# Two masked attention layers on eight cores: W turned by TensorE, inputs stored in blocks, keys stacked by halves

## What was changed

The transpose of W is no longer an input. TensorE transposes the high and low parts of W (32 transposes of 128x128) into PSUM, and ScalarE and VectorE copy them from there into `WT_part`. The larger part of W is loaded ahead of x, where it came after the second block; its parts are made at once. The 24 products of `warm` come ahead of the transposes, and write another bank. The projection waits once, for all of W. The inputs x, adj, W and v are laid out in HBM so that each load reads a contiguous share for each partition (8 KB for x and adj, 16 KB for v; W's two loads read columns of an 8 KB share). `stack_keys` has a parameter for half of the keys and waits only for the two pieces of that half; for the first pair the first half stands ahead of the load of v. The load of the second pair's keys waits for the last gather (`gat_done`).

```diff
-def gat_then_attention(nc, xT, x_own, adjT_in, W, WT, aT, x2T, v, out):
-    D, N = xT.shape
+def gat_then_attention(nc, xT, x_own, adjT_in, W, aT, x2T, v, out):
+    N, D = x2T.shape[1], x2T.shape[0]
...
-    xT_v = xT.rearrange("(c p) n -> p c n", p=P)
-    adj_v = adjT_in.rearrange("(t p) i -> p t i", p=P)
     x2_v = x2T.rearrange("(c p) n -> c p n", p=P)
-    v_v = v.rearrange("(t p) (c d) -> c p t d", p=P, d=P)
...
-        WT_sb = view(mask_space, at, F32, C, D)
-        at += C * D * 4
...
+        psWT = [bank[:, i, :].bitcast(F16).rearrange("p (g d) -> p g d", g=2) for i in range(C)]
...
-                    sp.dma_start(x_s[:, b % STAGES], xT_v[:, :, b * IB : (b + 1) * IB]).then_inc(x_in[b % STAGES], 16)
+                    sp.dma_start(x_s[:, b % STAGES], xT[b]).then_inc(x_in[b % STAGES], 16)
...
-                    sp.dma_start(adj_s[m % ADJS], adj_v[:, m * UT : (m + 1) * UT, :]).then_inc(adj_in[m % ADJS], 16)
+                    sp.dma_start(adj_s[m % ADJS], adjT_in[m]).then_inc(adj_in[m % ADJS], 16)
...
+                    if c == 1:
+
+                        sp.wait_ge(gat_done, MU)
                     sp.dma_start(k_s, x2_v[c]).then_inc(k_in, 16)
...
-                    sp.dma_start(v_s, v_v[c]).then_inc(v_in, 16)
-
-                def stack_keys(c):
-
-                    sp.wait_ge(k_hi, c * PIECES + PIECES)
-                    sp.wait_ge(k_lo, c * PIECES + PIECES)
-
-                    if c == 1:
+                    sp.dma_start(v_s, v[c]).then_inc(v_in, 16)
+
+                def stack_keys(c, k):
+
+                    done = c * PIECES + (k + 1) * PIECES // 2
+                    sp.wait_ge(k_hi, done)
+                    sp.wait_ge(k_lo, done)
+
+                    if c == 1 and k == 0:
                         sp.wait_ge(gat_done, MU)
-                    if c > 1:
+                    if c > 1 and k == 0:
                         sp.wait_ge(s_ready, (c - 1) * 2 * GROUPS)
-                    half = N // 2
+                    cols = slice(k * N // 2, (k + 1) * N // 2)
                     for e in range(2):
                         rows = slice(e * F, (e + 1) * F)
                         for part, upper in ((khi, 0), (klo, 1)):
-                            for k in range(2):
-                                to = slice((k ^ upper) * F, (k ^ upper) * F + F)
-                                cols = slice(k * half, (k + 1) * half)
-                                sp.dma_start(kT[c % 2][to, e, cols], part[rows, cols]).then_inc(kT_in, 16)
+                            to = slice((k ^ upper) * F, (k ^ upper) * F + F)
+                            sp.dma_start(kT[c % 2][to, e, cols], part[rows, cols]).then_inc(kT_in, 16)
 
                 def load_w(later):
                     cols = slice(HF, D) if later else slice(0, HF)
-                    sp.dma_start(Wsb[:, :, cols], W.rearrange("(c p) n -> p c n", p=P)[:, :, cols]).then_inc(w_in[later], 16)
+                    sp.dma_start(Wsb[:, :, cols], W[:, :, cols]).then_inc(w_in[later], 16)
 
                 load_w(0)
                 sp.dma_start(a_sb, aT).then_inc(a_in, 16)
-                sp.dma_start(WT_sb, WT.rearrange("(c p) n -> p c n", p=P)).then_inc(wt_in, 16)
+                load_w(1)
                 for b in range(XB):
                     load_x(b)
-                    if b == 1:
-                        load_w(1)
...
                 load_k(0)
                 load_src(6)
                 load_src(7)
+                stack_keys(0, 0)
                 load_v(0)
-                stack_keys(0)
+                stack_keys(0, 1)
                 for c in range(1, PAIRS):
                     load_k(c)
                     load_v(c)
-                    stack_keys(c)
+                    for k in range(2):
+                        stack_keys(c, k)
...
-                    if n in (0, BLOCKS):
-
-                        pe.wait_ge(w_lo, quarter + 2)
+                    if n == 0:
+
+                        pe.wait_ge(w_lo, 3)
...
-                        nc.tensor.matmul(bank[:, 0, 0:P], ident16[:], ident16[:], start=True, stop=True)
+                        nc.tensor.matmul(bank[:, WARM, 0:P], ident16[:], ident16[:], start=True, stop=True)
 
 
                 pe.wait_ge(consts, 12)
 
+                warm(24)
+                for part, made in ((0, w_hi), (1, w_lo)):
+                    pe.wait_ge(made, 2)
+                    for hc in range(C):
+                        cols = slice(0, HF) if hc == 0 else columns(hc)
+                        for c in range(C):
+                            last = nc.tensor.transpose(psWT[2 * part + hc // 2][:, hc % 2, c * P : (c + 1) * P], Wh[:, part, c, cols], ident16[:])
+                    last.then_inc(wt_turned, 1)
+                pe.wait_ge(a_split, 2)
                 pe.wait_ge(wt_hi, 1)
-                warm(24)
-                pe.wait_ge(a_split, 2)
                 pe.wait_ge(wt_lo, 1)
...
-                    if i == 1:
+                    if i == 2:
...
                 weights_high(0)
-                act.wait_ge(wt_in, 16)
-                act.activation(WT_part[:, 0], WT_sb, ACT.Copy, scale=W_UP).then_inc(wt_hi, 1)
+                weights_high(1)
+                act.wait_ge(wt_turned, 1)
+                for i in range(2):
+                    last = act.activation(WT_part[:, 0, 2 * i : 2 * i + 2], psWT[i], ACT.Copy)
+                last.then_inc(wt_hi, 1)
...
                     x_high(b)
-                    if b == 1:
-                        weights_high(1)
...
                 weights_low(0)
-                dve.wait_ge(wt_hi, 1)
-                nc.vector.scalar_tensor_tensor(WT_part[:, 1], WT_sb, W_UP, WT_part[:, 0], ALU.mult, ALU.subtract).then_inc(wt_lo, 1)
+                weights_low(1)
+                dve.wait_ge(wt_turned, 2)
+                for i in range(2):
+                    last = nc.vector.tensor_copy(WT_part[:, 1, 2 * i : 2 * i + 2], psWT[2 + i])
+                last.then_inc(wt_lo, 1)
...
                     x_low(b)
-                    if b == 1:
-                        weights_low(1)
...
+        def in_blocks(t, width):
+
+            return np.ascontiguousarray(t.reshape(-1, P, t.shape[1] // width, width).transpose(2, 1, 0, 3))
...
-            "xT": np.ascontiguousarray(turned(x).T),
+            "xT": in_blocks(turned(x).T, rows),
             "x_own": np.ascontiguousarray(x[own]),
-            "adjT": np.ascontiguousarray(turned(adj[own], 1).T),
-            "W": np.ascontiguousarray(W.transpose(1, 0, 2).reshape(W.shape[1], -1)),
-            "WT": np.ascontiguousarray(W.transpose(0, 2, 1).reshape(-1, W.shape[1])),
+            "adjT": np.ascontiguousarray(turned(adj[own], 1).T.reshape(-1, 4, P, rows).transpose(0, 2, 1, 3)),
+            "W": np.ascontiguousarray(W.transpose(1, 0, 2).reshape(-1, P, W.shape[0] * F).transpose(1, 0, 2)),
             "aT": np.ascontiguousarray(a.reshape(-1, 2, 2, F).transpose(1, 3, 0, 2).reshape(P, -1, 2)),
             "x2T"
...
-            "v": np.ascontiguousarray(turned(v)),
+            "v": np.ascontiguousarray(turned(v).reshape(-1, P, v.shape[1] // P, P).transpose(2, 1, 0, 3)),
```

More of the change, by code:

```diff
@@ L265, in gat_then_attention @@
         psH = [bank[:, b, :].rearrange("p (t d) -> p t d", t=PB) for b in (6, 7)]
+        psWT = [bank[:, i, :].bitcast(F16).rearrange("p (g d) -> p g d", g=2) for i in range(C)]
         psW = bank[:, 5, 0 : C * 2 * H].rearrange("p (c n) -> p c n", c=C)
         psX = bank[:, 4, :]
+        WARM = 4
         psT = bank[:, 5, 0 : P + H]
@@ L276, in gat_then_attention @@
         w_in = named("w_in", 2)
-        wt_in = sem("wt_in")
+        wt_turned = sem("wt_turned")
         a_in = sem("a_in")
@@ L1268, in weights_low @@
                 def weights_low(later):
-                    dve.wait_ge(w_hi, 2 * later + 1)
+                    dve.wait_ge(w_hi, later + 1)
                     cols, to = (slice(HF, D), slice(HX, DX)) if later else (slice(0, HF), slice(0, HF))
@@ L1276, in _ @@
                 weights_low(0)
-                dve.wait_ge(wt_hi, 1)
-                nc.vector.scalar_tensor_tensor(WT_part[:, 1], WT_sb, W_UP, WT_part[:, 0], ALU.mult, ALU.subtract).then_inc(wt_lo, 1)
+                weights_low(1)
[3 more added lines that the diff above has]
+                last.then_inc(wt_lo, 1)
                 x_low(0)
-                dve.wait_ge(w_hi, 2)
+                dve.wait_ge(w_hi, 3)
                 nc.vector.scalar_tensor_tensor(
```

## The computation

```python
hp = einsum('nd,hdf->hnf', x, W)                  # x 4096x512, W 8x512x64
f_src, f_dst = hp . a[:, :64], hp . a[:, 64:]
e = where(adj > 0, leaky_relu(f_src_i + f_dst_j, 0.2), -9e15)
x = layernorm(x + elu(concat_heads(softmax(e) @ hp)))
s = where(adj > 0, (x @ x2.T per head) / 8, -9e15)
x = layernorm(x + concat_heads(softmax(s) @ v))
```

## The kernel as it stood

| what | value |
|---|---|
| median of 3 runs | 554.95 us |
| the profiled execution | 559.14 us, span 557.6 us on the slowest core (cores 544.7 to 557.6) |
| PE (TensorE products) busy | 484.5 us, 87% |
| DVE (VectorE) busy | 485.7 us, 87% |
| ACT (ScalarE) busy | 418.6 us, 75% |
| DMA queue of loads | 32032 packets, 48.26 MB, 30.6% of 16 engines' span |
| one load of x, 1024 KB, issue to landing | 13.8 us |
| one load of x2T, 2048 KB | 11.3 us |
| one load of v, 2048 KB | 10.3 us |
| one load of adjT, 1024 KB | 7.5 us (into adj_space) |
| load of the transpose of W, 1024 KB | 8.2 us |
| loads of W, 256 KB and 768 KB | 3.1 us and 19.8 us |

### One profiled run, no edit

How to read it: one execution, slowest core, us unless ns; L and a number is a source line. 1 busy time by engine, 2 the same in 40 slices (tenths; PEclk the granted TensorE clock), 3 DMA queues, 4 the chain that set the end, 5 groups by cost and what they waited for, 6 DMA issues and landing times.

```text
span 557.6 us, 18209 instructions; the slowest of 8 cores (544.7 to 557.6 us)
## 1 busy us (share of the span) xinstructions
PE 484.5 (87%) x7362; PEld 384.6 (69%) x7362; DVE 485.7 (87%) x601; ACT 418.6 (75%) x538; POOL 36.1 (6%) x46
## 2 busy tenths in 40 slices
PE   1779889999999998766467999999999999999991
PEld 1679879999999997766444656666565656656551
DVE  1555899999999997999379999789997999899996
ACT  2366789999999899999249686698667976566650
POOL 2000000000000000000020003010211002020200
PEclk9789999999999999798789899999999999999997
DMA  7976863000000130029302496004650060000002
GB/s 182 290 249 165 290 216 107 5 21 2 22 22 4 34 140 22 1 79 248 133 0 80 104 237 190 2 2 108 199 149 2 1 153 2 1 1 3 2 1 75
DMA packets 32113, 49.41 MB, mean 89 GB/s; under 512 B 1304, under 2 KB 18712, under 8 KB 31520
## 3 DMA queue, kind: packets, MB, share of 16 engines
q1 hardware_dynamic: 32032, 48.26, 30.6%
HBM read 38.80 MB, written 1.06 MB: 71 GB/s over the span
## 4 chain that ended last, share of the span: by engine, by line
PE 45%; DVE 21%; issue 16%; ACT 11%; DMA 5%; DVEq 1%; SPq 1%; POOLq 0%; POOL 0%; ACTq 0%
PE bank L705 8%; PE bank L723 8%; PE bank L592 7%; PE bank L698 5%; DVE mask_space L1259 5%; ACT mask_space L855 5%; DMA mask_space<-in_xT 5%; PE bank L709 4%; PE bank L625 4%; PE bank L727 4%; PE bank L618 4%; DVE mask_space L1068 3%; ACT mask_space L932 2%; DVE mask_space L1252 2%; DVE mask_space L1082 2%
## 5 line engine op out<-in xcount | busy, mean ns | idle before, releaser
L932 ACT ACTIVATE mask_space<-bank,shift 128x1024 f32<-128x1024 f32 x128 | 142.9, 1119 | 58.5 <-PE bank L709 44.6
L1259 DVE TENSOR_TENSOR mask_space<-mask_space 128x1024 f16<-128x1024 f32 x128 | 153.4, 1228 | 15.0 <-ACT mask_space L932 9.1
L855 ACT ACTIVATE mask_space<-src_space,dst_up 128x512 fp8e4<-128x512 f32 x224 | 141.1, 713 | 0.0
L625 PE MATMUL bank<-mask_space 128*128 128x65 f16 x1408 | 124.0, 202 | 10.6 <-issue 6.4
L618 PE MATMUL bank<-mask_space 128*128 128x130 f16 x1344 | 110.2, 222 | 11.5 <-DVE mask_space L1082 7.2
L723 PE MATMUL bank<-x_hi_space,mask_space 128*128 128x129 f16 x1024 | 106.6, 221 | 8.0 <-DVE mask_space L1259 7.4
L723 PEld LDWEIGHTS bank<-x_hi_space,mask_space 128*128 128x128 bf16 x1024 | 92.1, 98 | 30.5 <-issue 19.1
L727 PE MATMUL bank<-x_hi_space,mask_space 128*128 128x65 f16 x1024 | 103.2, 193 | 0.0
L592 PE MATMUL bank<-w_space,x_hi_space 128*128 128x128 f16 (+1 forms) x1024 | 95.2, 226 | 6.5 <-DVE w_space L1281 4.1
L625 PEld LDWEIGHTS bank<-mask_space 128*128 128x128 fp8e4 x1408 | 91.1, 103 | 11.3 <-issue 11.3
L727 PEld LDWEIGHTS bank<-x_hi_space,mask_space 128*128 128x128 f16 x1024 | 90.7, 98 | 11.7 <-issue 0.3
(11 more groups left out here) (137 smaller groups left out, 535.5 us busy)
## 6 DMA issues: line engine op xcount, KB each, us to landing
mask_space<-in_xT SPq DMA_DIRECT2D x8, 1024.0 KB, 13.8
hp_space<-in_x2T SPq DMA_DIRECT2D x4, 2048.0 KB, 11.3
hp_space<-in_v SPq DMA_DIRECT2D x4, 2048.0 KB, 10.3
adj_space<-in_adjT SPq DMA_DIRECT2D x5, 1024.0 KB, 7.5
x_lo_space<-x_lo_space SPq DMA_DIRECT2D x16, 256.0 KB, 6.3
mask_space<-x_lo_space SPq DMA_DIRECT2D x16, 256.0 KB, 4.8
X<-in_adjT SPq DMA_DIRECT2D x3, 1024.0 KB, 7.3
src_space<-src_scratch SPq DMA_DIRECT2D x8, 256.0 KB, 4.0
```

What stands on the lines that cost most here:

```text
L625: last = nc.tensor.matmul(to[:, at : at + F1], rows, both[:, o, :], start=(first and o == 0), stop=(m == UNITS - 1), skip_group_check=True,)
L855: last = act.activation(steps[:, n % STEPS, t * IB : (t + 1) * IB], src_bc[:, h % 2, :], ACT.Relu, bias=dst_up[:, jt, h : h + 1], scale=ST ...
L932: act.activation(E[:, G % RING, :], psS[G % 2], ACT.Exp, bias=shift[:, h : h + 1], scale=SCALE).then_inc(e_ready, 1)
L1259: nc.vector.tensor_tensor(plo[:, G % RING, :], E[:, G % RING, :], Ehi[:, G % RING, :], ALU.subtract).then_inc(plo_done, 1)
```

## Measured

New time over old: 0.9845, so faster.

The changed kernel takes 547.78 us (median of 4 runs, 546.46 its shortest) against 555.73 us for the kernel before beside it (4 runs). The ratio is 0.9845, with a 95% interval of 0.9807 to 0.9884: faster by 1.6%, 7.9 us between the medians. In one of the four runs of the changed kernel (564.26 us), and in every run of the kernel with only the inputs in blocks, the cores of one die or another had a lower clock and took longer; ratios leave such runs out.

A forecast was written before the change was run, and what follows sets the result against it. The prediction took the head to be held by loads, then by TensorE, with the third block of x setting the products' start. It summed 554.95 - 3.6 (head) - 1.5 (end of first layer) = 549.9 us, range 545.8 to 553.6.

The forecast's parts named there:

- 3.6 us at the head: Start of the kernel: 1 MB less loaded ahead of the third block of x starts TensorE's products about 3.6 us earlier.
- 1.5 us at the end of the gathers: End of the first layer: holding the second pair's key load shortens TensorE's unexplained idle time, up to 2.7 us, counted 1.5.
- the one named first: Head: 1 MB less to load lets the third block of x land and the projection products begin about 3.6 us earlier.
- What bounds the head: Head: the third block of x landing sets when 336 gapless projection products start; 1 MB ahead costs 3.4 to 3.8 us.
- I take nothing for the longer pieces: Loads at the head: storing inputs so each load reads longer contiguous pieces was counted as no gain.
- Everything there is moved up by the same amount: After the projection VectorE has no idle time from 70 to 92 us, so the head's 3.6 us carries through there.
- The gaps and the traffic: End of first layer: if load traffic causes TensorE's 3.69 and 2.70 us gaps, holding the key load returns 1.5 us.
- The way to the other side: Between the layers: held key load stalls engines twice, adding 7.4 us less 3.6, giving 558.8 us; chance of slower 0.07.

## Looking back

### Why the prediction was right, and where it was not

The forecast was 549.9 us (545.8 to 553.6), made of 3.6 us at the head and 1.5 us at the end of the gathers. The measured time is 547.78 us, and the main cause is the one named first, with a condition that the forecast did not have: TensorE's projection is done 4.2 us earlier because x lands earlier, and this reaches the end only because the keys' traffic was moved away from the last gathers. With everything changed but the keys, the projection is done 3.9 us earlier and the kernel takes 0.9979 of the time before (0.9956 to 1.0002).

The total came out near the forecast in part by luck: a loss of 3.3 us behind the head that the forecast did not have was met by 3.2 us from stacking the keys by halves, which it put at nothing.

**What bounds the head: right for the kernel before.** The forecast said that the landing of the third block of x sets when TensorE's long row of products starts, and that 1 MB ahead of it is worth 3.4 to 3.8 us. With only W turned by TensorE, and its transpose not loaded, that block's rounding started 3.0 us earlier, and the end of the projection came 3.0 us earlier, on the mean of the cores: the mechanism, at a slightly smaller size.

**"I take nothing for the longer pieces": wrong.** With the inputs in blocks alone the rate of the loads from 8 to 26 us rose from 289 to 316 GB/s, and the projection was done 2.7 us earlier. The Trainium skill, in "DMA: Bandwidth & Descriptors", section "Why small descriptors are slow (HBM only)", states about 3 cycles of overhead for each packet beside one cycle for 32 bytes. An estimate from those figures is 3.5% between pieces of 2 and of 8 KB; the runs show the direction and a larger size, 9%. The forecast's head came out near the measured one (3.6 against 4.2 us) since the two gains, 3.0 and 2.7 us alone, do not add (3.9 to 5.0 us in the four profiles that have both). In the changed kernel the third block lands 5.5 us earlier, at 20.3 us, and is no longer waited for on seven of eight cores: the first product comes at 20.6 us, 0.4 later than before, behind W's transposes and copies, and TensorE then runs full. From 20 to 34 us the cores' TensorE issued 205 products on the mean where it had issued 145, at a mean granted clock of 0.98 of 2.4 GHz instead of 0.85; 60 products at 61 ns (288 of them took 17.68 us) are 3.7 us of the 4.2. No load of x is left in the chain that ended last, so quicker ones would win nothing there.

**"Everything there is moved up by the same amount": wrong as it stood.** This was the step that failed. With everything changed but the keys, so that the projection was done 3.9 us earlier, the stretch from the projection to the end of the gathers grew from 216.5 to 219.8 us (215.7 in a second profile of the kernel before). TensorE's unexplained gaps there grew from 4.0 to 7.3 us, and gave the head's gain back. The mean span of the cores says the same: it fell by 0.8 us over 10 runs.

**The gaps and the traffic: right in kind, too small in size.** The forecast took the gap beside the second pair's keys for traffic holding TensorE up, and counted 1.5 us of at most 2.7. The net is 2.4 us, but the part on the keys (the held load and the stacking by halves) does more: in the changed kernel it is worth 5.6 us of that stretch. Without the held load the stretch was 2.3 us longer; with the keys stacked in one piece behind the load of v it was 3.2 us longer. The forecast spoke only of the held load. Without the part on the keys the other parts lengthened the stretch by 3.3 us.

That traffic sets the length of the gaps is shown by four kernels that differ in nothing else: with less of it beside the last gathers, the gaps fell from 7.3 us to 5.2 (load held), 4.5 (stacking by halves) and 2.6 (both). Where they stand is set by TensorE's program: always 125 or 126 products apart, and 32 products further from the end once 32 transposes were added at the head. TensorE waits there for its own instructions. The traces have a DMA queue whose packets are marked as instructions, 59 or 60 of 16,384 bytes in an execution, and 125 products with 125 weight loads make 250 instructions. All 114 gaps of over 0.5 us, in nine profiles of eight cores, end 1.2 to 1.8 us after the end of such a packet. The bulk transfers delay its start: at the point with 127 products left the packet started 7.2 us after TensorE had passed the point before where the keys were left as they were, and 1.9 us after it in the changed kernel (means of the cores); the gaps there were 3.2 to 7.0 us and 0 to 1.8 us.

The Trainium skill, in "Runtime: NRT & Kernel Launch", section "Instruction fetch mechanics", says that instructions are refilled in blocks of 16 KiB, 256 instructions, by a DMA queue of the sequencer. The spacing and the size of the packets agree. The Trainium skill calls the cost of a block's boundary mostly hidden in the same section; here a single gap reached 7.0 us with the DMA engines full.

Why the packets waited longer when only the head was changed is not settled. Two things were seen: with W turned alone the program's points moved from 220 and 95 products before the end to 252, 127 and 1, so one more lay under the traffic (gaps of 5.9 us); with blocks alone, the points where they were, the later gap was up to 6.0 us (5.4 us in all, on six cores). No run shifted the points by themselves.

**The way to the other side: did not come.** The forecast feared two stalls of 3.7 us when the held load runs beside the serial chain between the layers. From the end of the gathers to the first exponential it was 14.2 us before and 14.6 after, and 14.6 also with everything changed but the keys, where no load was held back.

**The slowest core.** The sum on the mean of the cores is 6.5 us. The medians of the slowest core differ by 7.9 us; in the profiles the gathers end within 12.1 us of each other by core before and within 3.5 us after. The forecast was made from the slowest core alone, whose two gaps sum to 6.4 us where the mean is 4.0.

### What to carry to other kernels

A gain at the head has to be followed to the end: a mark in each stage, taken on all cores, showed that 3.9 us were won and 3.3 of them lost again 200 us later. Idle time of TensorE without a releaser that stands at even distances in its program, in a stretch where the DMA engines are full, is taken away by moving bulk transfers to where they are still early enough; here that was worth 5.6 us, more than the shorter head. The packets of the instruction queue tell whether such a gap is a wait for instructions. And a saving in a stage that two chains share ends where the other chain begins: two changes worth 3.0 and 2.7 us alone gave 4.2 together, as TensorE itself then filled the stage.

### What the runs showed of the hardware

- Loads in pieces of 8 KB that lie side by side, instead of pieces of 2 KB, ran at 316 instead of 289 GB/s for each of eight cores loading at once (8 to 26 us).
- In the last gathers TensorE's gaps stand 125 or 126 products apart, and each ends 1.2 to 1.8 us after a 16,384-byte packet of the instruction queue. They reached 7.0 us with the DMA engines full; in the changed kernel, at the point where the transfers end or have ended, they are 0 to 1.8 us.
- Such a packet started only after TensorE had passed the point before: 0.7 to 1.7 us after it at the last point of the changed kernel, with the DMA engines idle, and 6.2 to 8.6 us after it with the engines full.
- A gap also costs afterwards: behind a gap of 3.55 us, 125 products took 5.46 us, where 125 take 4.07 us at full clock (250.65 us in the chain of the changed kernel). The granted clock of that core was 1.00 early in the gap (246 to 248 us), 0.50 from 249.5 to 252 us and 1.00 again from 253 us.
